# Second routing's exponentials and sums on ScalarE, last norms of the second attention on VectorE, copies for the third head moved to GpSimd's mixture loop

**Profile.** One profiled execution on the slowest core, in us unless ns is written; L12 is line 12 of the kernel. 1 busy time (PEld: TensorE's weight loads), 2 busy tenths in 40 slices (PEclk: granted clock), 3 DMA queues, 4 the chain that ended last, 5 costly groups with the idle time before them and its releaser, 6 DMA issues.

```text
span 634.9 us, 16313 instructions
## 1 busy us (share of the span) xinstructions
PE 562.7 (89%) x5394; PEld 289.0 (46%) x5394; DVE 518.2 (82%) x1136; ACT 340.1 (54%) x675; POOL 249.3 (39%) x456
## 2 busy tenths in 40 slices
PE   4899899968878799967999999999999779996997
PEld 2444588725644255533444343333433325553443
DVE  6798886877889778848899999999999786766896
ACT  3878776555545333434555565555655463343654
POOL 3475010301772168872344443444334100234452
PEclk9999999987998799979999999999999899997999
DMA  8600200240000000002566656666666000001110
GB/s 316 214 2 2 69 3 2 40 117 2 4 2 0 2 2 3 3 1 69 155 179 176 175 170 162 180 181 169 163 173 182 4 2 2 2 3 31 38 50 33
DMA packets 34912, 48.89 MB, mean 77 GB/s; under 512 B 6756, under 2 KB 26800, under 8 KB 34472
## 3 DMA queue, kind: packets, MB, share of 16 engines
q1 hardware_dynamic: 34424, 47.40, 26.4%
q10 hardware_dynamic: 432, 0.73, 0.3%
HBM read 47.29 MB, written 0.82 MB: 76 GB/s over the span
## 4 chain that ended last, share of the span: by engine, by line
PE 44%; DVE 41%; ACT 6%; issue 4%; POOL 3%; DMA 1%; DVEq 0%; ACTq 0%; POOLq 0%
PE PS L228 29%; DVE PS L1115 9%; DVE SHARED L1264 5%; DVE SHARED L1789 4%; DVE PS L1128 3%; PE PS L2021 2%; ACT SHARED L1093 2%; PE PS L2027 2%; DVE MB L1915 2%; ACT SHARED L1064 2%; PE PS L1893 2%; DVE REC L2035 1%; DVE PS L1915 1%; DVE STAT L394 1%; DVE XN L410 1%
## 5 line engine op out<-in xcount | busy, mean ns | idle before, releaser
L1093 ACT ACTIVATE SHARED<-PS 128x512 f16<-128x512 f32 x96 | 57.1, 597 | 71.8 <-DVE PS L1128 68.2
L228 PE MATMUL PS<-XH,UH 128*128 128x512 f16 x232 | 89.9, 387 | 6.2 <-DVE PS L1115 3.4
L228 PE MATMUL PS<-XL,UH 128*128 128x512 f16 x232 | 89.5, 386 | 0.0
L228 PE MATMUL PS<-XH,UL 128*128 128x512 f16 x232 | 89.4, 385 | 0.0
L2002 ACT ACTIVATE SHARED<-PS 128x512 f32<-128x512 f32 x96 | 52.2, 595 | 64.9 <-PE PS L228 49.7
L228 PE MATMUL PS<-SHARED,DNH 128*128 128x512 f16 x232 | 69.9, 383 | 4.6 <-DVE SHARED L1264 3.7
L1264 DVE TENSOR_TENSOR SHARED<-PS,SHARED 128x512 f16<-128x512 f32 x96 | 62.0, 686 | 6.8 <-ACT SHARED L1093 3.4
L1064 ACT ACTIVATE SHARED<-PS 128x512 f32<-128x512 f32 x96 | 57.2, 597 | 17.4 <-PE PS L228 15.0
L1022 POOL CAST DNH<-DF 128x128 f16<-128x128 f32 x58 | 19.0, 327 | 117.2 <-DMA DF<-in_down 100.7
L1128 DVE TENSOR_TENSOR PS<-PS,SHARED 128x512 f32<-128x512 f32 x92 | 59.7, 694 | 3.8
L1115 DVE TENSOR_TENSOR PS<-SHARED,PS 128x1024 f32<-128x1024 f32 x46 | 56.5, 1229 | 6.7 <-PE PS L228 0.7
(11 more groups left out here) (345 smaller groups left out, 1275.5 us busy)
## 6 DMA issues: line engine op xcount, KB each, us to landing
SHARED<-w_rows_dram SPq DMA_DIRECT2D x31, 384.0 KB, 3.6
SHARED<-w_rows_dram SPq DMA_DIRECT2D x30, 256.0 KB, 3.8
UF<-in_up SPq DMA_DIRECT2D x58, 128.0 KB, 3.4
SHARED<-w_rows_dram SPq DMA_DIRECT2D x31, 128.0 KB, 2.7
DF<-in_down SPq DMA_DIRECT2D x58, 64.0 KB, 3.0
V<-in_up SPq DMA_DIRECT2D x2, 1024.0 KB, 9.1
SHARED<-in_down SPq DMA_DIRECT2D x4, 512.0 KB
SHARED<-t_values_dram SPq DMA_DIRECT2D x2, 1024.0 KB, 10.5
```

The lines of the kernel that those rows point to most:

```text
L228: last = pe.matmul(dst, l, r, start=start and i == 0, stop=stop and i == len(pairs) - 1)
L1093: act.activation(HHI[:, u, hf, :], bank(4 + hf) if m == 1 else HF[:, hf, :], ACT.Copy).then_inc(sem("e_high"), 1)
```

**Timings so far.**

- time, median of 3 runs: 635.67 us (635.35 to 637.15)
- profiled execution, its own time: 636.67 us
- its span: 634.9 us
- granted TensorE clock, mean: 0.962
- busy: TensorE / VectorE / ScalarE / GpSimd: 562.7 / 518.2 / 340.1 / 249.3 us
- chain that ended last: TensorE / VectorE / ScalarE / issue / GpSimd: 44% / 41% / 6% / 4% / 3%

**Reference program.**

```python
# mixing: softmax over keys, then times group_prob, then values and wo
# feed-forward with 64 experts, on h = layernorm(x):
logits = h @ gate_w.T                    # 64 experts
probs = softmax(logits)
top, idx = top_k(probs, 8)
top = top / (sum(top) + 1e-20)
y = sum over the 8 chosen e of top_e * (silu(h @ w_gate[e].T) * (h @ w_up[e].T)) @ w_down[e].T
# the last feed-forward routes in the same way to 2 of 8 experts
```

**Change tried.**

- Second routing (`route_act`, `route_dve`, m = 1): VectorE no longer subtracts the row's largest logit from all 64. It negates the largest (ZS[1]) and forms the differences of the top eight alone (D8). ScalarE takes the exponentials of D8, and then, tile by tile, those of the logits with the negated largest as bias, and sums each row as it goes (`accum_out`). The sum of the top eight comes from D8.
- `route_pe`, second and third routing: the logit products of tile b wait for tile b's low half, not for all eight.
- The last tile's transpose goes to bank 4 and no longer waits for the low half of the tile before; in the second and the third attention.
- Second attention: VectorE multiplies the last part (tile 7, j = 3) by the group probabilities instead of GpSimd; it also scales tiles 6 and 7 (`ln_apply`) instead of ScalarE (`next_act`), and GpSimd no longer prepares ScalarE's bias for them. The last operations of VectorE are reordered.
- `threefold(pool, 2)`, GpSimd's copies of weights for the third attention's head, moves from before the mixture to behind its second chunk.
- The semaphore of the gains is merged with another one, and counts are shifted to match.

```diff
--- before.py
+++ after.py
@@ -173,7 +173,7 @@
         HVE, HRS = sb("HVE", [128, 2]), sb("HRS", [128, 2])
         LG, LE, LM, LK = (piece(at, NB * E2).rearrange("p (b e) -> p b e", b=NB) for at in (6144, 6656, 7168, 7680))
-        M8 = sb("M8", [128, NB, 8])
+        M8, D8 = sb("M8", [128, NB, 8]), sb("D8", [128, NB, 8])
         I8 = sb("I8", [128, NB, 8], u32)
         I8F = sb("I8F", [128, NB, 2])
         ZS = sb("ZS", [128, 4, NB])
@@ -261,7 +261,7 @@
             ):
                 act.dma_start(dst, src).then_inc(sem("ld_late" if name in LATE else "ld_" + name), 16)
             act.wait_ge(sem("ld_gains"), 16)
-            act.activation(G[:], GF[:], ACT.Tanh).then_inc(sem("gains_done"), 1)
+            act.activation(G[:], GF[:], ACT.Tanh).then_inc(sem("n_exp"), 1)
         def pool_consts(pool):
             pool.memset(EPS[:], -0.5).then_inc(sem("consts"), 1)
@@ -474,19 +474,23 @@
                                   ALU.subtract).then_inc(sem("xt_low"), 4)
+        def turn_bank(b):
+            return bank(4)[:, 0:128] if b == NB - 1 else bank(7)[:, 128:256]
+
         def turn_one_pe(pe, a, j, k, b):
             pe.wait_ge(sem("ln_xn"), NB * k + b + 1)
-            pe.wait_ge(sem("xt_low"), NB * j + b)
+            if b < NB - 1:
+                pe.wait_ge(sem("xt_low"), NB * j + b)
             pe.wait_ge(sem("x_att"), NB * a + min(b + 2, NB))
-            pe.transpose(bank(7)[:, 128:256], XN[:, b, :], EYE[:]).then_inc(sem("xt_turned"), 1)
+            pe.transpose(turn_bank(b), XN[:, b, :], EYE[:]).then_inc(sem("xt_turned"), 1)
         def turn_one_act(act, j, b):
             act.wait_ge(sem("xt_turned"), NB * j + b + 1)
-            act.activation(XH[:, b, :], bank(7)[:, 128:256], ACT.Copy).then_inc(sem("xt_high"), 1)
+            act.activation(XH[:, b, :], turn_bank(b), ACT.Copy).then_inc(sem("xt_high"), 1)
         def turn_one_dve(dve, j, b):
             dve.wait_ge(sem("xt_high"), NB * j + b + 1)
-            dve.tensor_tensor(XL[:, b, :], bank(7)[:, 128:256], XH[:, b, :], ALU.subtract).then_inc(sem("xt_low"), 1)
+            dve.tensor_tensor(XL[:, b, :], turn_bank(b), XH[:, b, :], ALU.subtract).then_inc(sem("xt_low"), 1)
         XHh = [XH[:, 4 * i:4 * i + 4, :].rearrange("p b s -> p (b s)") for i in range(2)]
@@ -653,7 +657,7 @@
             b, w = n // 2, n % 2
             if n == 0:
-                pe.wait_ge(sem("n_exp"), 1)
+                pe.wait_ge(sem("n_exp"), 2)
                 pe.wait_ge(sem("g_in"), 2)
             pe.wait_ge(sem("m_c"), n + 1)
             if w == 0 and b >= 1:
@@ -674,7 +678,7 @@
             pe.wait_ge(sem("m_out"), b + 1)
             if b == 0:
-                pe.wait_ge(sem("n_exp"), 2)
+                pe.wait_ge(sem("n_exp"), 3)
             if b >= 1:
                 pe.wait_ge(sem("m_heads"), b)
             for w in range(2):
@@ -837,7 +841,7 @@
             t5_act(act)
         def mlstm_dve(dve):
-            dve.wait_ge(sem("gains_done"), 1)
+            dve.wait_ge(sem("n_exp"), 1)
             dve.wait_ge(sem("ld_cells"), 80)
             dve.tensor_scalar(LSG[:], LNS[:], G[:, 0:1], None, ALU.mult).then_inc(sem("ln_scale"), 1)
             route_weights_dve(dve)
@@ -862,7 +866,7 @@
             turn_tail_dve(dve, 7, 8)
         def mlstm_pool(pool):
-            pool.wait_ge(sem("n_exp"), 2)
+            pool.wait_ge(sem("n_exp"), 3)
             pool.tensor_scalar(ENT, ENT, 1e-6, None, ALU.add).then_inc(sem("n_eps"), 1)
             for b in range(4, 8):
                 pool_zeros(pool, b)
@@ -876,7 +880,7 @@
         ROUTES = ((E0, W_R0), (E2, W_R2), (E3, W_R3))
-        R_EXP = (None, 1 + NB + 1, 1 + NB + 1)
+        R_EXP = (None, 1 + NB + 2, 1 + NB + 1)
         def route_pe(pe, m):
             E, w = ROUTES[m]
@@ -885,11 +889,12 @@
             if m == 0:
                 pe.wait_ge(sem("wr_split"), 2)
             if m:
-                pe.wait_ge(sem("xt_low"), NB * MOE_TURN[m])
                 logits = bank(6)[:, 0:NB * E].rearrange("p (b e) -> p b e", b=NB)
             for b in range(NB):
                 if m == 0 and b in (0, 4, 7):
                     pe.wait_ge(sem("xt_low"), NB + (4 if b == 0 else 7 if b == 4 else NB))
+                if m:
+                    pe.wait_ge(sem("xt_low"), NB * MOE_TURN[m] - NB + b + 1)
                 pairs = [(XH[:, b, :], WH[:, ws]), (XL[:, b, :], WH[:, ws]), (XH[:, b, :], WL[:, ws])]
                 last = products(pe, logits[:, b, :], pairs)
             last.then_inc(sem("r_logits"), 1)
@@ -906,7 +911,13 @@
             E = ROUTES[m][0]
             if m > 0:
                 act.wait_ge(sem(f"r{m}_step"), R_EXP[m])
-                act.activation(LE[:, :, 0:E], (LE if m == 1 else LM)[:, :, 0:E], ACT.Exp).then_inc(sem("r_exp"), 1)
+                if m == 2:
+                    act.activation(LE[:, :, 0:E], LM[:, :, 0:E], ACT.Exp).then_inc(sem("r_exp"), 1)
+                    return
+                act.activation(D8[:], D8[:], ACT.Exp).then_inc(sem("r_exp"), 1)
+                for b in range(NB):
+                    act.activation(LE[:, b, 0:E], LG[:, b, 0:E], ACT.Exp, bias=ZS[:, 1, b:b + 1], accum_out=ZS[:, 0, b:b + 1])\
+                        .then_inc(sem("r_exp"), 1)
         def route_turn_act(act, m):
@@ -938,18 +949,18 @@
                 step(dve.max(M8[:, b, :], LG[:, b, 0:E]), b == NB - 1)
             if m == 1:
-                step(dve.tensor_tensor(le, lg, along(M8[:, :, 0], E), ALU.subtract))
+                step(dve.tensor_scalar(ZS[:, 1, :], M8[:, :, 0], -1.0, None, ALU.mult), False)
+                step(dve.tensor_tensor(D8[:], M8[:], along(M8[:, :, 0], 8), ALU.subtract), False)
                 assert steps[0] == R_EXP[m]
                 for b in range(NB):
                     step(dve.match_replace(LM[:, b, 0:E], M8[:, b, :], LG[:, b, 0:E], -3e38), b == NB - 1)
-                step(dve.tensor_tensor(lk, lm, lg, ALU.not_equal))
-                dve.wait_ge(sem("r_exp"), m)
-                step(dve.tensor_reduce(ZS[:, 0, :], le, AX, ALU.add))
+                step(dve.tensor_tensor(lk, lm, lg, ALU.not_equal), False)
+                dve.wait_ge(sem("r_exp"), 1)
+                step(dve.tensor_reduce(ZS[:, 2, :], D8[:], AX, ALU.add))
+                dve.wait_ge(sem("r_exp"), NB + 1)
+                step(dve.scalar_tensor_tensor(ZS[:, 3, :], ZS[:, 0, :], 1e-20, ZS[:, 2, :], ALU.mult, ALU.add), False)
                 step(dve.tensor_tensor(le, le, lk, ALU.mult))
-                step(dve.tensor_reduce(ZS[:, 1, :], le, AX, ALU.add))
-
-                step(dve.scalar_tensor_tensor(ZS[:, 2, :], ZS[:, 0, :], 1e-20, ZS[:, 1, :], ALU.mult, ALU.add))
-                step(dve.reciprocal(ZS[:, 3, :], ZS[:, 2, :]))
+                step(dve.reciprocal(ZS[:, 3, :], ZS[:, 3, :]))
                 dve.tensor_tensor(le, le, along(ZS[:, 3, :], E), ALU.mult).then_inc(sem("w1_weights"), 1)
                 return
             if m == 2:
@@ -965,7 +976,7 @@
             step(dve.tensor_tensor(lk, over(IOTA[:], NB), along(I8F[:, :, 0], E), ALU.is_equal))
             step(dve.tensor_tensor(lg, over(IOTA[:], NB), along(I8F[:, :, 1], E), ALU.is_equal))
             step(dve.tensor_tensor(lk, lk, lg, ALU.add))
-            dve.wait_ge(sem("r_exp"), m)
+            dve.wait_ge(sem("r_exp"), NB + 2)
             step(dve.tensor_reduce(ZS[:, 0, :], le, AX, ALU.add))
             step(dve.reciprocal(ZS[:, 1, :], ZS[:, 0, :]))
             step(dve.tensor_tensor(le, le, along(ZS[:, 1, :], E), ALU.mult))
@@ -1189,6 +1200,7 @@
                     moe_pool_down(pool, 1, c + 1, 1 - u, h + u)
             step(0, 0, 0)
             step(1, 1, 0)
+            threefold(pool, 2)
             with pool.Fori(1, CH2 // 2 - 1) as i:
                 step(2 * i, 0, i)
                 step(2 * i + 1, 1, i)
@@ -2005,7 +2017,7 @@
             pool.wait_ge(sem("a_exp"), 4 * (NB + b) + j + 1)
             pool.tensor_tensor(PG[:, j, :].rearrange("p (g s) -> p g s", g=4),
                                PF[:, j, :].rearrange("p (g s) -> p g s", g=4), over(GPT[:, b, :], 4), ALU.mult)\
-                .then_inc(sem("a_group"), 1)
+                .then_inc(sem("a_group_last" if b == NB - 1 and j == 3 else "a_group"), 1)
         def att_pv(pe, a, b, u, j):
@@ -2021,7 +2033,10 @@
                 pe.matmul(bank(4 + u)[32 * g:32 * g + 32, 128:256], ONE8[:, j, :], PF[:, j, 128 * g:128 * g + 128],
                           start=j == 0, stop=j == 3, skip_group_check=True)
             if a == 1:
-                pe.wait_ge(sem("a_group"), 4 * b + j + 1)
+                if b == NB - 1 and j == 3:
+                    pe.wait_ge(sem("a_group_last"), 1)
+                else:
+                    pe.wait_ge(sem("a_group"), 4 * b + j + 1)
             src = PG if a == 1 else PF
             for g in range(4):
                 last = pe.matmul(bank(4 + u)[32 * g:32 * g + 32, 0:128], V32[:, b, 4 * g + j, :], src[:, j, 128 * g:128 * g + 128],
@@ -2147,7 +2162,7 @@
             att_high(act, a, NB - 1, 1)
```

(25 more changed lines are left out.)

**Effect.** Change in run time: -0.45%.

The changed kernel took 634.17 us (median of 15 runs, 632.23 to 639.74) beside 637.60 us for the kernel before in the same comparison. The ratio is 0.9955, 95% interval [0.9935, 0.9976]: 2.9 us less, between 1.5 and 4.1.

The account below looks back on a forecast made before the run. The prediction saw a chain of waits passing between engines, then VectorE alone forming expert weights and pacing the mixture's loop. Savings of 1.9 + 0.1 + 0.6 - 0.1 = 2.5 us gave 633.2 us, range 631.8 to 635.0.

Parts of the forecast that it names:

- Attention's tail and the overlapped logit products: End of the second attention up to the second routing's logits: earlier products, scaling and logit products together save 1.9 us.
- the overlapped logit products: Second routing: 21 of 24 logit products run beside the last two copies instead of waiting together, saving 0.6 to 0.8 us.
- VectorE the fourth: Attention's tail: VectorE takes one of GpSimd's last four products, so value products and last residual come about 0.6 us earlier.
- Scaling the last tile on VectorE: Attention's tail: drops GpSimd's 0.27 us and turns ScalarE's 0.50 into about 0.3, saving 0.5 to 0.7 us.
- Copies moved into the mixture's loop: GpSimd's copies for the third head move into idle time of the loop, at a cost of 0.1 us.
- Second routing: VectorE's chain falls some 1.5 us, but ScalarE's nine exponentials delay Silu and gate products: net gain 0.1, minus 0.8 to plus 0.8.
- Third routing: Before the third routing: the same overlap of logit products saves 0.6 us, on a chain that TensorE then carries.
- The strongest way to the other side: Second routing: nine short exponentials at 0.6 us each take 5.6, gate products end 3.2 us later than forecast; kernel 636.4 us.

**Why the prediction was right in its total, and where it was not.**

The main cause of the measured gain (ratio 0.9955 [0.9935, 0.9976], 2.9 us) is the shorter way from the second attention's last tile to the second routing's logits: 2.3 us less (11.53 us instead of 13.85), with another 0.56 us in front of the third routing. The kernel with everything but the routing part has the same 11.53 and 7.23 us; its time alone (ratio 0.9975 [0.9943, 1.0006]) is too uncertain to size the gain. The routing part alone took 636.19 us beside 636.78 (ratio 1.0007 [0.9972, 1.0043]): no gain.

**Attention's tail and the overlapped logit products, forecast 1.9 us: right, measured 2.32 (2.59 in a second profile, where five products of the last residual passed at a higher clock).** The mechanisms were the forecast ones, with their sizes shifted. GpSimd does three products (3.75 us) and VectorE the fourth, in 1.20 us and not the 0.69 of VectorE's other operations of this size. By the traces of the kernel before and of the changed one, from the start of the last exponentials, the last reciprocal comes 0.71 us earlier (forecast 0.6), and the new order of VectorE's operations brings the last residual another 0.25 forward. Scaling the last tile on VectorE gives 0.45 (forecast 0.5 to 0.7), the overlapped logit products 0.87 (forecast 0.6 to 0.8). In kernels with one part only, the tail gave 0.82 us and the overlap 0.88. The last 0.6 us exist only with the parts together:

- VectorE's scaling of the last tile takes 0.41 us in the changed kernel. With the copies for the third head left where they were, GpSimd runs one beside it, and it takes 0.83.
- The last transpose, given its own bank, no longer waits 0.29 us for the low half of the tile before.

The slower operations beside GpSimd agree with the Trainium skill, page "SBUF — State Buffer", section "SBUF: two separate sides": VectorE and GpSimd share one pair of ports, which an operation of either holds for its whole length, for VectorE when it works in a two-port mode or reads two SBUF inputs. In this case's traces the scaling takes 0.32 us for the tile before the last; for the last one it ended 0.08 us after the GpSimd instruction that had started just before it, be it a cast of 0.40 us or a copy of 0.82. VectorE's product (1.20 against 0.69 us) ended 0.54 us after GpSimd's third.

**Copies moved into the mixture's loop, forecast 0.1 us lost: the sign was wrong.** They give about 0.4 us, by the first point above; this is the difference of two traces, and no run moved the copies alone. In the loop their cost does not show: from its first wide product to the third attention's last reciprocal, the second profile of the changed kernel has 269.2 us (301.73 to 570.89) and the kernel with the routing part alone, which leaves the copies in their old place, 269.3 (303.67 to 572.92).

**Second routing, forecast 0.1 us gained, between minus 0.8 and plus 0.8: mis-sized; this is the step that failed.** The forecast had the mechanism: VectorE's chain gets shorter (alone from 8.30 to 7.28 us), but ScalarE's exponentials get longer, Silu comes later, and the gate products of the second chunk hold the transposes of the weights. But it priced the late gate products only as idle time of TensorE, with nothing for the clock behind the pause. The nine exponentials with their eight reads of the sum last 2.9 us, just over the 2 to 2.8 assumed. The transposes then started 8.76 and 9.67 us behind the logits, where they had started after 8.36. The first products that use the spread weights, which is what the loop waits for, started 11.36 and 11.61 us behind the logits instead of 10.15: 1.2 to 1.5 us lost. With only the routing part the loss there is 0.2 us (10.35). The difference is TensorE's clock: the gate products started 7.16 or 7.17 us behind the logits in all three profiles with the routing part in this order, but in the changed kernel's two profiles, behind pauses of 3.88 and 2.95 us, all or some of the gate products and transposes ran at half clock; in the profile of the routing part alone, behind a pause of 3.54 us, none did. With the transposes put ahead of the gate products they started 7.37 us behind the logits, which shows that it was these products, and not the weights, that held them. At full clock the forecast's mechanism costs 0.2 us, which is inside its range; the other 1.0 to 1.3 us are gate products and transposes at half clock.

**Third routing, forecast 0.6 us: right, 0.56** (from the last reciprocal to the copy of the logits 7.23 us instead of 7.79; 7.24 with the overlap alone). Three of 24 products are left behind the last low half.

**The total.** Forecast were 2.5 us, the comparison gave 2.9 (1.5 to 4.1). In the traces the whole way from the attention's last exponentials to the loop's first wide product is 33.37 us before (271.60 to 304.97) and 32.25 in the second profile of the changed kernel (269.48 to 301.73), 1.12 less; with the 0.55 of the third routing this makes 1.7 us. That lies inside the interval of the comparison, and also inside that of the second comparison of the same kernel, ratio 1.0001 [0.9968, 1.0034]; together they speak for a gain nearer 1.7 than 2.9 us. The two comparisons also differ in how often the clock was low: of the changed kernel's 27 executions those with a mean granted clock of 0.962 or more took 631.8 to 636.5 us and those with 0.959 or less 637.6 to 641.0, and of the latter there were 2 of 15 in the first comparison and 6 of 12 in the second. So it is probably in part luck that the first one came out so close to the forecast. Without the routing part the same way is 31.09 us, 2.28 less, and with the 0.56 of the third routing 2.84. So the total came out near the forecast with the tail's term too small, the routing's too large, and the copies' of the wrong sign.

**The strongest way to the other side** was that each short exponential costs as much as a wide one, 0.6 us. It did not come: the pairs pass at 0.33 us.

What stays open: what decides in which executions TensorE's clock falls at the start of the mixture. From the products that spread the weights on, half clock stood in one of two profiles of the changed kernel and in those with the overlap alone, with the tail alone and with the transposes first; full clock in the other one of the changed kernel and in those of before, of the routing part alone and of everything but the routing part. It is thus not tied to the routing part. Whether that part makes it more frequent, these profiles can't tell. The four profiled executions with half clock there took 638.40 to 640.42 us, the other four 631.29 to 636.67. They also differ in what came before: TensorE ran the logit products at half clock in all eight, and full clock came 3.1 to 3.3 us behind the start of the copy of the logits in the second profile of the changed kernel and in those with the overlap alone, the tail alone and the transposes first, which all fell back to half clock once more before the loop, but 1.0 to 2.3 us behind it in the other four, of which only the first profile of the changed kernel fell back.

**What to carry to other kernels.**

Work taken from the busiest engine shortens the way only if that engine's result is what the next stage waits for; follow also what the receiving engine does next (here the late Silu), through the in-order queue of the third engine, to the instruction that really starts the stage. Small steps on one dependent chain add up well, but price them together: a copy on GpSimd did not delay the last tile's scaling on ScalarE (0.50 us), and doubled it (0.83 against 0.41) once it stood on VectorE. And where a stage is entered at either clock, compare distances between marks within executions of equal clock, since the total moves by more than the change.

**What the runs showed of the hardware that I had not expected.**

- A row sum taken by ScalarE beside a 128x64 exponential is an instruction of its own (ACTIVATION_READ_ACCUMULATOR, 0.19 us); a pair passes every 0.33 us.
- A 128x128 f32 scaling on VectorE took 0.32 us for the tile before the last, 0.41 behind the start of a GpSimd cast of 128x256 to f16 (0.40 us), and 0.83 behind the start of a GpSimd copy of 128x768 f16 (0.82 us): in the last two it ended 0.08 us after GpSimd's instruction.
- At the start of the mixture TensorE ran in some executions at half clock (granted 0.61 in a stretch of 10 us) where it was as busy as in others at the full 2.4 GHz. The way from the transposes to the loop then took 14.3 to 15.4 us instead of 11.2 to 11.3. The pause of TensorE ahead of the transposes was 1.7 us in the kernels with the overlap or the tail alone, which fell to half clock behind it, and 1.6 to 1.7 us in the kernel before and in the one without the routing part, which did not; a pause of 3.54 us also left the full clock. The Trainium skill, page "TensorE: Matmul & The Clock Gate", section "What's actually happening", has a gate that gives 1.2 or 2.4 GHz by recent activity; the two levels are seen here as 0.43 and 0.215 us for one 512-column product.
